# A graph attention layer: the first pass over three row tiles, with four accumulation banks

### Which function is being tuned?

```python
h = jnp.maximum(_layernorm(x, axis=-1), 0.0)
H = h @ W_fc + b_fc
s_src = H @ w_att[:d]
s_dst = H @ w_att[d:]
scores = s_src[:, None] + s_dst[None, :] + b_att
scores = jnp.where(A > 0, scores, -1e9)      # A: 8192 x 8192, int32
alpha = jax.nn.softmax(scores, axis=1)
x = x + alpha @ H
```

### What does the change do?

`acc` grows from two banks to four and is also what the H stage accumulates into (`g_acc` is now another name for it); the two small products (norms of W, mean of g) get two banks of their own, `side_acc`. The first pass covers row tiles 0, 1 and 2, each waiting only for its own transposes ahead of its first piece. From row tile 3 on bank and slot are i mod 4, and row tile i waits for the epilogue of row tile i - 4 instead of i - 2. On VectorE the four masks of tile 2 and its first transpose come right after `s_dst` is kept, its other transposes after the first low parts; the masks of tile 3 take the place of those of tile 2 between the low parts.

```diff
--- before.py
+++ after.py
@@ -55,6 +55,7 @@
 AHEAD = 6
 RING = 4
 UNROLL = 8
+FIRST_ROWS = 3
 POOL_PART = 2
 DVE_PARTS = [0, 1, 3]
 
@@ -153,9 +154,10 @@
         row_max, neg_row_max = den, lonely
 
 
-        acc = ctx.enter_context(nc.psum_tensor("acc", [P, 2, 512], F32))
+        acc = ctx.enter_context(nc.psum_tensor("acc", [P, RING, 512], F32))
         turn_acc = ctx.enter_context(nc.psum_tensor("turn_acc", [P, 2, 512], F32))
-        g_acc = ctx.enter_context(nc.psum_tensor("g_acc", [P, GT, 512], F32))
+        side_acc = ctx.enter_context(nc.psum_tensor("side_acc", [P, 2, 512], F32))
+        g_acc = acc
 
 
         weights_in = sem("weights_in")
@@ -285,7 +287,7 @@
                 sp.wait_ge(s_dst_kept, 1)
                 sp.dma_start(scratch.rearrange("(p t) -> p t", t=NT), s_dst[:]).then_inc(gen_scratch, 16)
                 sp.wait_ge(gen_scratch, 16)
-                sp.wait_ge(transposed, 2 * F)
+                sp.wait_ge(transposed, FIRST_ROWS * F)
                 sp.dma_start(gen_s_dst, scratch.partition_broadcast(P)).then_inc(gen_s_dst_in, 16)
                 for slot in range(RAW_TILES):
                     sp.wait_ge(raw_in[slot], 16 * Q * (1 + (slot < AHEAD - RAW_TILES)))
@@ -403,7 +405,7 @@
             pe.wait_ge(w_sq_ready, 1)
             pe.wait_ge(consts, 2)
             for k in range(KH):
-                mm = nc.tensor.matmul(acc[:, 0, 0:D], ones_n[:], w_sq[:, k], start=(k == 0), stop=(k == KH - 1))
+                mm = nc.tensor.matmul(side_acc[:, 0, 0:D], ones_n[:], w_sq[:, k], start=(k == 0), stop=(k == KH - 1))
             mm.then_inc(norms_psum, 1)
             with pe.Fori(1, NG // 2 - 1) as w:
                 two_groups(w)
@@ -416,36 +418,37 @@
 
             def direct_products():
 
-                pe.wait_ge(transposed, 2 * F)
                 for first, end in PIECES:
                     from_pool = sum(t % 4 == POOL_PART for t in range(end))
                     pe.wait_ge(lo_dve, end - from_pool)
                     wait(pe, lo_pool, from_pool)
-                    for parity in range(2):
+                    for row in range(FIRST_ROWS):
+                        if first == 0:
+                            pe.wait_ge(transposed, F * (row + 1))
                         for t in range(first, end):
                             for part in range(2):
-                                mm = product(parity, parity, t, part)
+                                mm = product(row, row, t, part)
                         if end == NT:
                             mm.then_inc(summed, 1)
                     if end == NT - LAST_PIECE:
 
                         pe.wait_ge(g_sum_ready, 1)
-                        nc.tensor.matmul(g_acc[:, 0, 0:D], ones_n[:], g_sum, start=True, stop=True).then_inc(g_mean_psum, 1)
+                        nc.tensor.matmul(side_acc[:, 1, 0:D], ones_n[:], g_sum, start=True, stop=True).then_inc(g_mean_psum, 1)
 
                 def row_tile(i, bank, slot):
                     pe.wait_ge(transposed, F * (i + 1))
-                    pe.wait_ge(out_ready, i - 1)
+                    wait(pe, out_ready, i - RING + 1)
                     pe.nop(nofuse=True)
                     for t in range(NT):
                         for part in range(2):
                             mm = product(bank, slot, t, part)
                     mm.then_inc(summed, 1)
 
-                for i in range(2, RING):
-                    row_tile(i, i % 2, i)
+                for i in range(FIRST_ROWS, RING):
+                    row_tile(i, i, i)
                 with pe.Fori(1, NT // RING) as w:
                     for n in range(RING):
-                        row_tile(RING * w + n, n % 2, n)
+                        row_tile(RING * w + n, n, n)
 
             def general_products():
                 pe.wait_ge(g_ready, NT)
@@ -668,7 +671,7 @@
             def largest_norm():
 
                 dve.wait_ge(norms_psum, 1)
-                nc.vector.tensor_reduce(w_norm_sq[:], acc[:, 0, 0:D], AX.X, ALU.max).then_inc(norm_max, 1)
+                nc.vector.tensor_reduce(w_norm_sq[:], side_acc[:, 0, 0:D], AX.X, ALU.max).then_inc(norm_max, 1)
 
             def bound():
                 dve.wait_ge(norm_root, 1)
@@ -719,6 +722,9 @@
             dve.wait_ge(extremes_ready, 2)
             nc.vector.tensor_scalar(extremes[:, 1:3], least[:], -1.0, None, ALU.mult).then_inc(extremes_ready, 1)
             nc.vector.tensor_copy(s_dst[:], g_ext[:, :, D]).then_inc(s_dst_kept, 1)
+            for f in range(F):
+                make_mask(2, f, 2, 1)
+            transpose_mask(2, 2, 0)
             dve.wait_ge(extremes_all_ready, 1)
             nc.vector.tensor_scalar(neg_m[:], extremes_all[:, 0:1], -1.0, None, ALU.mult).then_inc(neg_m_ready, 1)
 
@@ -745,23 +751,23 @@
                                                ALU.mult, ALU.subtract).then_inc(lo_dve, 1)
 
             def epilogue(w, n):
-                i, parity = RING * w + n, n % 2
+                i = RING * w + n
                 dve.wait_ge(x_res_in[n], 16 * (w + 1))
                 nc.vector.tensor_tensor(shifted, x_res[:, n], b_all[:], ALU.add).then_inc(epi_step, 1)
                 dve.wait_ge(summed, i + 1)
-                nc.vector.tensor_scalar(lonely[:], acc[:, parity, D:NV], 0.0, None, ALU.is_equal).then_inc(epi_step, 1)
-                nc.vector.tensor_scalar(den[:], acc[:, parity, D:NV], TINY, inv_bound[:, 0:1], ALU.max, ALU.mult).then_inc(epi_step, 1)
+                nc.vector.tensor_scalar(lonely[:], acc[:, n, D:NV], 0.0, None, ALU.is_equal).then_inc(epi_step, 1)
+                nc.vector.tensor_scalar(den[:], acc[:, n, D:NV], TINY, inv_bound[:, 0:1], ALU.max, ALU.mult).then_inc(epi_step, 1)
                 dve.wait_ge(epi_step, EPI_STEPS * i + 3)
                 nc.vector.reciprocal(rden[:], den[:]).then_inc(epi_step, 1)
                 nc.vector.scalar_tensor_tensor(base, g_mean, lonely[:, 0:1], shifted, ALU.mult, ALU.add).then_inc(epi_step, 1)
                 dve.wait_ge(epi_step, EPI_STEPS * i + 5)
                 wait(dve, stored[n], 16 * w)
-                nc.vector.scalar_tensor_tensor(y_out[:, n], acc[:, parity, 0:D], rden[:, 0:1], base,
+                nc.vector.scalar_tensor_tensor(y_out[:, n], acc[:, n, 0:D], rden[:, 0:1], base,
                                                ALU.mult, ALU.add).then_inc(out_ready, 1)
 
             def ring(w):
                 for n in range(RING):
-                    i, parity = RING * w + n, n % 2
+                    i = RING * w + n
                     for f in range(F):
                         make_mask(i, f, n, w + 1)
                     epilogue(w - 1, n)
@@ -775,6 +781,8 @@
 
             dve.wait_ge(es_ready, 2)
             low_parts(0)
+            for f in range(1, F):
+                transpose_mask(2, 2, f)
 
             def direct_rows():
 
@@ -784,15 +792,11 @@
                     if f == 0:
                         dve.wait_ge(part_sum, NG)
                         nc.vector.tensor_reduce(g_sum, g_part[:].rearrange("p n d -> p d n"), AX.X, ALU.add).then_inc(g_sum_ready, 1)
-                    make_mask(2, f, 2, 1)
+                    make_mask(3, f, 3, 1)
 
                 dve.wait_ge(g_mean_psum, 1)
-                nc.vector.tensor_copy(g_mean, g_acc[:, 0, 0:D]).then_inc(g_mean_ready, 1)
-
-                for f in range(F):
-                    transpose_mask(2, 2, f)
-                for f in range(F):
-                    make_mask(3, f, 3, 1)
+                nc.vector.tensor_copy(g_mean, side_acc[:, 1, 0:D]).then_inc(g_mean_ready, 1)
+
                 for f in range(F):
                     transpose_mask(3, 3, f)
                 ring(1)
```

### Where does the old version spend its time?

How to read it: one execution, slowest core, us unless ns; L and a number is a source line. 1 busy time by engine, 2 the same in 40 slices (tenths; PEclk the granted TensorE clock), 3 DMA queues, 4 the chain that set the end, 5 groups by cost and what they waited for, 6 DMA issues and landing times.

```text
span 1079.9 us, 22391 instructions
## 1 busy us (share of the span) xinstructions
PE 1004.4 (93%) x8582; PEld 866.7 (80%) x8582; DVE 732.7 (68%) x1235; ACT 92.8 (9%) x244; POOL 198.7 (18%) x311
## 2 busy tenths in 40 slices
PE   4788383999999999999999999999999999999997
PEld 3566262888888888888888888888888888888886
DVE  4689399977766666677766666677766666777511
ACT  3567470000000000000000000000000000000000
POOL 3243472211111111111111111110111111100000
PEclk9999687999999999999999999999999999999999
DMA  9941178998888888888888888888888888870000
GB/s 225 244 120 59 32 145 161 223 217 173 173 173 162 160 162 161 163 161 169 175 169 160 163 160 163 160 165 171 175 166 155 167 162 162 162 163 19 19 10 11
DMA packets 60631, 160.34 MB, mean 148 GB/s; under 512 B 6848, under 2 KB 23616, under 8 KB 60608
## 3 DMA queue, kind: packets, MB, share of 16 engines
q0 software_dynamic: 36864, 134.23, 65.4%
q1 hardware_dynamic: 23040, 25.18, 7.7%
q10 hardware_dynamic: 704, 0.66, 0.2%
HBM read 285.87 MB, written 8.39 MB: 272 GB/s over the span
## 4 chain that ended last, share of the span: by engine, by line
PE 84%; DVE 4%; issue 4%; DMA 4%; ACT 1%; POOL 1%; ACTq 0%; DVEq 0%; POOLq 0%; SPq 0%
PE acc L414 83%; DMA g_mem<-x 3%; DMA shift_terms<-L_gnn_b_att 1%; DVE stats L592 1%; PE g_acc L389 1%; ACT g_mem L553 1%; DVE g_mem L744 1%; DVE mask L685 0%; DVE newton L614 0%; DVE late L599 0%; POOL raw L234 0%; DVE mean_var L595 0%; PE turn_acc L380 0%; DVE turned L690 0%; DVE neg_mean L637 0%
## 5 line engine op out<-in xcount | busy, mean ns | idle before, releaser
L414 PE MATMUL acc<-g_mem,turned 128*128 128x257 f16 x8192 | 923.5, 274 | 37.9 <-DVE g_mem L744 14.2
L414 PEld LDWEIGHTS acc<-g_mem,turned 128*128 128x128 fp8e4 x8192 | 802.6, 98 | 159.1 <-issue 31.1
L685 DVE TENSOR_SCALAR mask<-raw 128x2048 fp8e4<-128x2048 bf16 x256 | 294.7, 1212 | 0.0
L234 POOL DMA_DIRECT2D raw<-adj x256 | 139.9, 549 | 669.1 <-DVE mask L685 654.8
L690 DVE STREAM_TRANSPOSE turned<-mask 128x512 int32<-128x512 int32 x256 | 245.6, 1015 | 0.1
L752 DVE TENSOR_SCALAR lonely<-acc 128x1 f32<-128x1 f32 x64 | 10.1, 158 | 288.8 <-PE acc L414 288.8
L389 PE MATMUL g_acc<-w_ext,y_t 128*128 128x258 f32 x256 | 72.2, 406 | 16.2 <-ACT g_mem L502 15.8
L389 PEld LDWEIGHTS g_acc<-w_ext,y_t 128*128 128x128 f32 x256 | 45.5, 198 | 24.8 <-ACT g_mem L502 14.3
L326 POOL TENSOR_TENSOR g_part<-g_part,g_mem 128x1024 f32<-128x1024 f32 x15 | 32.7, 2177 | 62.8 <-ACT g_mem L502 55.6
L380 PE MATMUL turn_acc<-ident,late 128*128 128x128 f32 x128 | 25.5, 282 | 15.7 <-POOL ident L317 11.2
L592 DVE BATCH_NORM_STATS2 stats<-g_mem 128x6 f32<-128x256 f32 x64 | 25.7, 404 | 18.5 <-DMA g_mem<-x 18.4
(11 more groups left out here) (54 smaller groups left out, 94.9 us busy)
## 6 DMA issues: line engine op xcount, KB each, us to landing
raw<-adj POOLq DMA_DIRECT2D x256, 512.0 KB, 9.1
g_mem<-x SPq DMA_DIRECT2D x32, 256.0 KB, 4.6
late<-x SPq DMA_DIRECT2D x64, 128.0 KB, 7.3
out<-late SPq DMA_DIRECT2D x64, 128.0 KB, 7.1
w_ext<-L_gnn_W_fc ACTq DMA_DIRECT2D x1, 256.0 KB, 3.9
wa_b<-L_gnn_w_att ACTq DMA_DIRECT2D x1, 256.0 KB, 5.7
b_all<-L_gnn_b_fc ACTq DMA_DIRECT2D x1, 128.0 KB, 9.7
shift_terms<-L_gnn_b_att ACTq DMA_DIRECT2D x1, 0.5 KB, 12.5
```

The source lines that it names most:

```text
L234: nc.gpsimd.dma_start(raw[q * QP:(q + 1) * QP, F * slot:F * (slot + 1)], adj_quarters[i, q]).then_inc(raw_in[slot], 16)
L414: return nc.tensor.matmul(acc[:, bank, 0:NV], at[:, slot, t // PACK, :, t % PACK], parts[:, t, part, 0:NV], start=(t == 0 and part == 0), ...
L685: nc.vector.tensor_scalar(mask[:, f], raw[:, F * slot + f], 0.0, None, ALU.is_gt, saturate=False).then_inc(masked, 1)
```

### What were the times without the change?

| | |
|---|---|
| time, median of 3 (lowest to highest) | 1082.65 us (1082.65 to 1083.07) |
| the profiled execution | 1081.68 us |
| its span | 1079.9 us |
| TensorE matmuls busy | 1004.4 us (93%) x8582 |
| of these the products with the masks (L414) | 923.5 us x8192 |
| VectorE busy | 732.7 us (68%) |
| ScalarE busy | 92.8 us (9%) |
| GpSimd busy | 198.7 us (18%) |

### Faster or slower?

Run time went down by 2.3%.

| | before | after |
|---|---|---|
| time, median of 4 | 1082.65 us | 1057.4 us (1056.65 to 1057.54) |
| the profiled span | 1079.9 us | 1055.6 us |

The ratio of after to before is 0.9768, 95% interval 0.9751 to 0.9785: 25 us less by the medians, 24.3 us less by the spans.

The account below looks back on a forecast made before the run. TensorE was taken to bound the kernel: with the pass ending at about 177 us, 61 tiles of 14.32 us end at 1050.6 us against 1074.2 before, 23 us less, or about 1060 us; range 1056 to 1066 us.

Parts of the forecast that it names:

- the stop behind the pass: TensorE after the first pass: stands still 14.06 us waiting for an accumulation bank; the change takes this wait off.
- The third row tile: Row tile 2 multiplied inside the first pass: 128 matmuls more, pass set by TensorE and ending between 175.8 and 178.4 us.
- What was to fall under the pass: The transposes of tile 3 (3.8 us) and the epilogue were to fall under the first pass.
- starts at once: Row tile 3 behind the pass: no wait, since its transposes and the epilogue fall under the pass; 61 tiles end at 1050.6 us.
- low clock in the pass behind 138.15 us: TensorE's last 336 matmuls of the pass: 37.6 us, with up to 2.6 us more since the clock was still low.
- its 177 us: Forecast end of the first pass, said as 177 us within 175.8 to 178.4 us.
- Masks beside the partition maximum: Masks of tile 2 in VectorE's 5.72 us wait: four masks and a transpose need 5.6 us, so they just fit.
- a risk of 5 us: Masks could hold up GpSimd's partition maximum: all behind it starts up to 5 us later, for 1065 us.
- The way to a slower kernel: Third tile stretches every piece, clock low through the pass: pass ends at 213 us, kernel near 1097 us; slower given 0.02.

### Why was the prediction right?

The forecast was 1060 us, between 1056 and 1066; measured are 1057.4 us, 25 us less than before.

**The main cause.** TensorE bounds this kernel from the end of the first pass on, 14.3 us for each row tile, so the time is set by when that stream starts and by how many tiles are then left. Before, 62 tiles were left at 184.82 us; after, 61 at 176.6 us. TensorE's idle time in front of its products fell from 37.9 to 16.4 us, which is 21.5 of the 24.3 us that the profiled span lost: 14.06 us of it is the stop behind the pass, which is gone, and 7.6 us are shorter stops within the pass. Another 2.6 us are the same matmuls in less busy time.

**The stop behind the pass is a wait for a bank.** This was argued from the order of VectorE's program, and it is shown. With four banks alone the kernel took 1067.34 us, 14.1 us less than before, and the stop of 14.06 us was gone. With two banks and VectorE's masks and transposes in the new order it took 1074.13 us, and TensorE went on as the first epilogue was done, 50 us after the tile's own transposes. With the first epilogues moreover put ahead of the masks it took 1068.09 us, with two banks still. So either cure is enough: a bank more, or the epilogue moved out from behind the 12.8 us of masks and transposes (170.31 to 183.10 us) that stood ahead of it.

**The third row tile fills the pass.** It was counted as 128 matmuls more, and the pass was to end between 175.8 and 178.4 us, TensorE now setting its pace. It ended at 176.6 us. With the change's banks and order but two tiles in the pass the kernel took 1067.74 us, so the third tile is worth about 10 us: 14.3 us of work went into a pass in which TensorE had stops and a low clock. 61 tiles then ended at 1050.09 us, forecast 1050.6.

**What was to fall under the pass.** The transposes of tile 3 did, they were done at 172.7 us. The first epilogue did not: it ended at 178.8 us, behind the masks of tile 4. This cost nothing, since row tile 3 has a bank of its own; the forecast's reason for "starts at once" was half right.

**The clock.** The forecast allowed up to 2.6 us for a low clock in the pass behind 138.15 us, and its 177 us hold about 1.2 of them. None came: 264 matmuls took 29.68 us, 112 ns each. The third tile shortened the stop in front of them from 3.73 to 1.38 us, and the granted clock stayed at 1.00 (2.4 GHz) where it had been 0.50 (1.2 GHz). About half of this was taken back: the stretch began 0.25 us later than reckoned, and the product for the mean of g, 0.43 us, was not in the sum. So the pass ended 0.4 us ahead of the forecast, and the clock is not why the measured time lies 2.6 us under 1060. About 1 us of that is rounding (the sum's own terms give 23.6 us less than 1082.65 us, 1059 us), about 0.5 us the earlier end of the stream, and 1 us is that the medians fell by 25.3 us and the spans by 24.3, which is within the spread of the runs.

**Masks beside the partition maximum.** They were forecast to fit, just, with a risk of 5 us. They fit: the negated maximum, `neg_m`, came 0.3 us later, 0.16 of it since GpSimd's idle time ahead of the maximum was 5.71 us and not 5.55, the rest since that execution reached this point later. The risk was real in another place. With these masks moved behind the first low parts, beside GpSimd's tensor operations, four masks took 7.02 us instead of 4.62, two of GpSimd's operations took twice as long, TensorE waited 10.96 us for the transposes, and the kernel took 1062.0 us, 4.6 us more than the change.

**The way to a slower kernel**, a low clock through the whole pass, did not come about: the clock was at its lower level only within the first three pieces, 48 matmuls, and at 1.00 from 136 us on. (Its price of 1097 us is 2 us over what its own terms give: 213 us, 61 tiles of 14.32 us and the 8.4 us from the end of the stream to the measured time.)

Of the stops that are left in the pass one of 3.10 us is for the transposes of tile 2, and two, 1.75 and 1.38 us, are for GpSimd's low parts. GpSimd spends 5.2 us on issuing loads between its parts; with the last addition and these loads put later the kernel took 1054.64 us, 3.6 us under the change beside it. Keeping the clock up with matmuls that nobody reads gained nothing with any order of GpSimd's work (1058.12 us in the change, 1057.28 with the addition and the loads a little later, 1055.41 with the loads much later): what the higher clock won came back as longer stops for the parts, and in the change itself the longer stop of 3.75 us let the clock fall again.

### What carries over to other kernels?

Look at what an engine waits for at the seam between two stages, and ask whether it is the resource (a bank) or the place of the releasing work in another engine's program; here moving the epilogue forward, with the masks of one tile taken early, was worth as much as two more banks, 14 us. A stage that is paced by its producers has room for work of the next stage: put in as much as makes the bounding engine the slow one, and prepare its inputs while the preparing engine stands idle for something else. Speed up an early stretch only if no wait follows it; otherwise the wait grows, and here it even cost the clock.

### What did the runs show of the hardware?

- The stop of 2.8 us ahead of the last piece of the pass was followed by a clock of 1.00 in three of the five kernels with two tiles in the pass (48 matmuls in 5.54 us in two of them) and by 0.50 in the other two: 48 matmuls in 8.40 us with VectorE's new order alone, and 11 matmuls from 167 to 169 us with four banks alone. A stop of 2.98 us behind the pass was followed by the upper clock (40 matmuls in 4.64 us), one of 2.66 us in the pass by a slower stretch (216 matmuls in 25.95 us against 24.31), and those of 3.73, 3.75 and 14.06 us by the lower clock. So nearly the same stop, of under 3 us, was followed by either clock. This may be part of why the runs of one kernel lie up to 4 us apart; that was not measured, since each kernel has one trace.
- GpSimd stood idle for 5.55 to 5.98 us ahead of a partition maximum whose own operation is 0.38 us, and then for another 6.8 to 7.6 us ahead of its next tensor operation. TensorE's idle 10.20 us ahead of its first products (112.5 to 122.7 us, the first gap being 113.7 to 119.4 us) are the largest stop that is left. The Trainium skill ("GPSIMD Engine Reference", Instruction dispatch) gives about 6 us for the first call of a newly loaded function, with no instruction in the profile to show for it; the first gap agrees in size, though no row shows what fills it, and what the second is no run here tells.
